# Causal linear attention: off-diagonal block replaced by an f32 state of the first 128 tokens, and key and value loads issued by the scalar engine

**Profile.** How to read it: one execution, slowest core, us unless ns; L and a number is a source line. 1 busy time by engine, 2 the same in 40 slices (tenths; PEclk the granted TensorE clock), 3 DMA queues, 4 the chain that set the end, 5 groups by cost and what they waited for, 6 DMA issues and landing times.

```text
span 1463.3 us, 38014 instructions
## 1 busy us (share of the span) xinstructions
PE 1102.0 (75%) x12716; PEld 819.0 (56%) x12716; DVE 1169.8 (80%) x2394; ACT 857.3 (59%) x1263; POOL 686.4 (47%) x806
## 2 busy tenths in 40 slices
PE   5777988888837994777666664988888888649980
PEld 4665766666625663564434443866666666426660
DVE  6876999999956885886787776879999999748885
ACT  3455877777734553455555552768777777625550
POOL 6520255555563664112766665200455545636661
PEclk9898999999968998778666765999999999859995
DMA  8901111111102332110221110001111111113326
GB/s 297 407 26 34 44 49 49 48 47 49 42 26 77 89 89 80 44 46 10 55 55 52 48 52 5 19 14 42 49 48 49 48 47 51 31 48 89 89 70 183
DMA packets 124874, 98.63 MB, mean 67 GB/s; under 512 B 41584, under 2 KB 116848, under 8 KB 124784
## 3 DMA queue, kind: packets, MB, share of 16 engines
q1 hardware_dynamic: 115696, 78.71, 18.3%
q0 software_dynamic: 9088, 18.76, 3.9%
HBM read 24.61 MB, written 40.94 MB: 45 GB/s over the span
## 4 chain that ended last, share of the span: by engine, by line
DVE 32%; issue 21%; PE 21%; ACT 10%; POOL 6%; DMA 5%; SPq 3%; DVEq 1%; ACTq 1%; POOLq 0%
DVE negm L917 6%; POOL ys L1324 4%; PE banks_n L278 3%; PE banks_t L296 3%; PE banks_t L403 3%; DMA kst<-k_all 2%; SPq L1415 2%; DVE p_lo L1127 2%; ACT pf L738 2%; DVE negm L921 2%; DVE x_all L879 2%; DVE pf L1134 2%; PE banks_n L383 2%; PE banks_n L379 2%; ACT p_hi L616 2%
## 5 line engine op out<-in xcount | busy, mean ns | idle before, releaser
L610 ACT ACTIVATE pf<-banks_t 128x1536 f32<-128x1536 f32 x128 | 185.6, 1450 | 121.4 <-PE banks_t L410 119.9
L929 DVE TENSOR_TENSOR p_lo<-pf,p_hi 128x1536 f16<-128x1536 f32 x128 | 223.9, 1749 | 3.8 <-ACT p_hi L627 3.7
L1324 POOL DMA_INDIRECT ys<-q_all,dest x156 | 151.0, 968 | 115.9 <-ACT q_all L744 91.0
L1286 POOL TENSOR_SCALAR rs<-mv 128x2 f32<-128x2 f32 x32 | 44.3, 1385 | 343.0 <-DVE mv L970 285.2
L1260 POOL DMA_INDIRECT xs<-n_all,slot x128 | 164.5, 1285 | 55.4 <-issue 37.6
L403 PE MATMUL banks_t<-qst,kst 128*128 128x512 f16 x480 | 186.2, 413 | 4.4 <-DVE pf L932 2.2
L627 ACT CAST p_hi<-pf 128x1536 f16<-128x1536 f32 x128 | 188.7, 1474 | 1.1
L917 DVE TENSOR_REDUCE negm<-banks_n 128x4 f16<-128x1024 f32 x128 | 156.0, 1219 | 27.3 <-PE banks_n L383 18.9
L410 PEld LDWEIGHTS banks_t<-ident,negm 128*128 128x128 f16 x1536 | 119.6, 99 | 77.7 <-issue 3.8
L410 PE MATMUL banks_t<-ident,negm 128*128 128x128 f16 x1536 | 150.1, 221 | 0.0
L427 PE MATMUL bank_pv<-v_hl,p_hi 128*128 128x17 f16 x1920 | 118.8, 172 | 19.9 <-POOL p_lo L1296 17.9
(11 more groups left out here) (200 smaller groups left out, 2956.2 us busy)
## 6 DMA issues: line engine op xcount, KB each, us to landing
xs<-qst SPq DMA_DIRECT2D x20, 975.0 KB, 25.7
qst<-q_all SPq DMA_DIRECT2D x384, 32.0 KB
kst<-k_all SPq DMA_DIRECT2D x96, 128.0 KB
q_all<-xs SPq DMA_DIRECT2D x78, 130.0 KB
pf<-ys SPq DMA_DIRECT2D x32, 256.0 KB, 3.0
v_hl<-v_all SPq DMA_DIRECT2D x96, 68.0 KB, 2.1
ys<-q_all,dest POOLq DMA_INDIRECT x156
n_all<-L_ffn_w SPq DMA_DIRECT2D x4, 512.0 KB, 7.6
```

Source lines behind the costliest of these rows:

```text
L610: nc.scalar.activation(pf[:, g % 2, :, :, :].rearrange(flat), banks_t[:, :, :].rearrange("p a b -> p (a b)"), ACT.Exp, scale=HD ** -0.5).t ...
L929: nc.vector.tensor_tensor(lo, pf[:, g % 2, :, :, :].rearrange(flat), hi, ALU.subtract)\
L1324: nc.gpsimd.indirect_dma_start(ys, bass.IndirectOffsetOnAxis(ap=dest[:, t % YB, h:h + 1], axis=0), y_out[:, t % YB, h, :], None).then_inc( ...
```

**Timings so far.**

| | us |
|---|---|
| median of 3 runs (lowest, highest) | 1456.41 (1456.19, 1460.93) |
| the profiled execution | 1465.03 |
| its span, first to last instruction | 1463.3 |
| linear front, 590 to 684 | 94 |
| linear core, 684 to 898 | 214 |

**Task.**

```python
def _L0_attn_ref(x, Wq, Wk, Wv, Wo):          # x: layer-normed, 16 x 256 x 128; 16 heads of 8 channels
    ...
    q = jax.nn.elu(q) + 1.0
    k = jax.nn.elu(k) + 1.0
    kv = jnp.einsum('blhd,blhe->blhde', k, v)
    kv_cumsum = jnp.cumsum(kv, axis=1)
    k_cumsum = jnp.cumsum(k, axis=1)
    out = jnp.einsum('blhd,blhde->blhe', q, kv_cumsum)
    denom = jnp.clip(jnp.einsum('blhd,blhd->blh', q, k_cumsum), 1e-06, None)
    out = out / denom[..., None]
    return out.reshape(Bx, Lx, HIDDEN) @ Wo.T
```

**Patch.** Three things change, in the linear phase alone.

1. **The off-diagonal block goes.** The products are made for the two diagonal blocks only. In the front, new steps build per batch an f32 state of the first 128 tokens: PE transposes the keys (`front_keys`), ACT copies them (`keys_out`), PE multiplies them by the values and a column of ones (`front_state`), DVE keeps each head's own block (`state_own`, with a constant mask `own`), PE multiplies the second half's queries by it (`front_carry`), and ACT stores the result (`carry_out`). In the core, `values` starts each half of the heads with one f32 matmul that brings the stored result in. `qk_f` gets two buffers, so `qk_exp` waits for the step before the last, and for `front_carry` of the batch whose buffer it takes.
2. **The mask moves from GpSimd to PE, ACT and DVE.** A bf16 matmul of 512 columns adds a huge negative number to the masked entries of each block; ACT's rounding becomes a Relu, and DVE's remainder takes the maximum with 0 first. GpSimd has no work left in the linear core. The banks are used as three pairs in turn.
3. **ACT issues the key and value loads** of the next batch in the linear core; SP keeps the query loads. The loops are written out for three iterations, or peeled, where the turn of the banks asks for it.

```diff
+            def front_keys(ph, b, buf):
+                pe.wait_ge(ph["full_in"], b + 1)
+                if not (isinstance(b, int) and b == 0):
+                    pe.wait_ge(ph["carry_in"], b)
+                nc.tensor.transpose(k_turned, qk_f[:, buf, 1, 0:P], ident[:, :]).then_inc(ph["k_turn_done"], 1)
+            def front_state(ph, b, buf):
+                pe.wait_ge(ph["k_nat_in"], b + 1)
+                nc.tensor.matmul(state_sum.rearrange("p h d -> p (h d)"), k_nat[:, buf, :],
...
+            def front_carry(ph, b, buf):
+                pe.wait_ge(ph["state_in"], b + 1)
+                nc.tensor.matmul(carry_sum.rearrange("p a d -> p (a d)"), qk_f[:, buf, 0, P:2 * P],
...
+            def front_step(ph, b, buf, first=False, last=False, second=False):
                 front_v(ph, b)
                 front_qk(ph, b)
+                if not (ph["soft"] or first or second):
+                    front_carry(ph, b - 2, buf)
                 if not last:
                     front_turn(ph, b + 1)
                 if not first:
+                    if not ph["soft"]:
+                        front_keys(ph, b - 1, 1 - buf)
                     front_spread(ph, b - 1, 1 - buf)
+                    if not ph["soft"]:
+                        front_state(ph, b - 1, 1 - buf)
...
+            def products(ph, b, g, place):
+                pe.wait_ge(ph["qk_loaded"][g // 2], ph["n"] * (LOADS * B) + LOADS * (b + 1))
+                if not (isinstance(b, int) and b == 0 and g < 3):
+                    pe.wait_ge(ph["exped"], ph["n"] * (S * B) + b * S + g - 2)
+                for c in range(2):
+                    nc.tensor.matmul(banks[:, 2 * place + c, :], kst[:, g, c * P:(c + 1) * P],
+                                     qst[:, g, :, c * P:(c + 1) * P], start=True, stop=False, skip_group_check=True)
+                    ins = nc.tensor.matmul(banks[:, 2 * place + c, :], identb[:, :],
+                                           maskt[:, :, :].rearrange("p a b -> p (a b)"), start=False, stop=True,
...
-            def qk_exp(ph, b):
+            def qk_exp(ph, b, buf):
                 sc.wait_ge(ph["qk_done"], ph["n"] * B + b + 1)
-                if not (isinstance(b, int) and b == 0):
-                    sc.wait_ge(ph["qk_out"], b)
+                if not (isinstance(b, int) and b < 2):
+                    sc.wait_ge(ph["qk_out"], b - 1)
+                    sc.wait_ge(ph["carry_done"], b - 1)
...
+                if early and not second:
+                    carry_out(ph, b - 2)
                 if early:
+                    keys_out(ph, b - 1, 1 - buf)
                     spread_out(ph, b - 1, range(early))
...
-                    nc.scalar.copy(parts_of(ph, g)[0].rearrange(flat),
-                                   (banks_t if g % 2 else banks_n)[:, :, :].rearrange("p a b -> p (a b)"))\
+                    nc.scalar.activation(parts_of(ph, g)[0][:, 0:2, :, :].rearrange(flat),
+                                         banks[:, 2 * place:2 * place + 2, :].rearrange("p a b -> p (a b)"), ACT.Relu)\
...
+            def state_own(ph, b):
+                ve.wait_ge(ph["state_done"], b + 1)
...
             def front_step(ph, b, buf, first=False, last=False, before_last=False):
+                if not ph["soft"] and b >= 2:
+                    state_own(ph, b - 2)
                 v_low(ph, b)
```

More of the change, by code:

```diff
@@ L191, in build @@
         ys = nc.dram_tensor("ys", [2 * CAP + NTI * TS, P], F32).ap()
[L193 to L197, removed]
+        mx = mx_bank
+        psum = [banks[:, n, :] for n in range(6)]
         x_turned = psum[4:6]
@@ L321, in front @@
                 front_step(ph, B - 1, 1, last=True)
+                if not ph["soft"]:
+                    front_carry(ph, B - 2, 0)
+                    front_keys(ph, B - 1, 1)
                 front_spread(ph, B - 1, 1)
+                if not ph["soft"]:
+                    front_state(ph, B - 1, 1)
+                    front_carry(ph, B - 1, 1)
+                    pe.wait_ge(ph["carry_in"], B)
                 pe.wait_ge(ph["act_spread"], ph["n"] * (3 * B) + 3 * B)
@@ L445, in iteration @@
                         back_turn(ph, b - 1)
[L446 removed]
+                    if ph["soft"]:
+                        turned(ph, b, g)
+                    else:
+                        products(ph, b, g, (turn + g) % 3)
                     if g < 2 and place > 0:
@@ L600, in front, with exps @@
                 front_step(ph, B - 1, 1)
+                if not ph["soft"]:
+                    carry_out(ph, B - 2)
+                    keys_out(ph, B - 1, 1)
                 spread_out(ph, B - 1)
-            def exps(ph, b, g):
+                if not ph["soft"]:
+                    carry_out(ph, B - 1)
+            def exps(ph, b, g, place=0):
                 sc.wait_ge(ph["turned"], ph["n"] * (S * B) + b * S + g + 1)
@@ L689, in iteration @@
                         p_high(ph, b - 1, S - 1)
-                    exps(ph, b, g)
+                    exps(ph, b, g, (turn + g) % 3)
+                    if not ph["soft"] and g % 2 and not last:
+                        next_k(ph, b, g // 2)
                     if ph["soft"] and g == 1 and place > 1:
@@ L694, in iteration @@
                         pv_read(ph, b - 1, 1)
+                        if not ph["soft"]:
+                            next_v(ph, b - 1, 1)
                     if ph["soft"] and g == 2 and place > 1:
@@ L700, in iteration @@
                         pv_read(ph, b, 0)
+                        if not ph["soft"] and not last:
+                            next_v(ph, b, 0)
             def attention(ph):
@@ L1422, in next_v @@
             def next_v(ph, b, hf):
+                if not ph["soft"]:
+                    return
                 sy.wait_ge(ph["pv_done"], ph["n"] * (S * B) + b * S + 2 * hf + 2)
```

231 lines of the change are left out of this document (148 added, 83 removed).

**Outcome.** The edit saved 3.1% of the run time.

The changed kernel takes **1410.7 us** (median of 4) where the kernel before takes 1457.8: ratio 0.9689, 95% interval 0.9655 to 0.9722. The prediction of 1418 (1396 to 1448) held. Two things in its working did not: the core came out shorter than its sum, and the moved loads, said to be worth nothing, are worth 14 to 19 us here.

A forecast was written before the change was run, and what follows sets the result against it. The linear core was taken as bound by a chain repeating every 13.04 us, the front as paced by DVE. Core -58 and front +20 gave -38, taken from the median of 1456.4: 1418 us, range 1396 to 1448.

The forecast's parts named there:

- Core, -58: Linear core: a batch falls from 13.1 to 9.5 us, over 16 batches saving 58 us (ends 13 and 69).
- four fifths of the time at the upper level: Core clock: 0.8 of the time at 2.4 GHz (batch 8.8), 0.2 at 1.2 GHz (12.3), giving 9.5 us.
- A batch that slows becomes denser and should get the clock back: Core, PE: share of the batch 75% at full clock, 92% at half, so a slow batch should regain the clock.
- Division 3.2 to 1.36: Linear core, DVE: the division takes 3.2 us with GpSimd's selections beside it, 1.36 without.
- Loads on ACT, 0: Core: moving key and value loads from SP saves nothing; a key load left there is late but covered.
- cover of 1.8: Core: PE waits 1.8 us per batch for the division's transpose anyway, hiding late loads; without it, 11 us.
- ACT's issues, nothing on the chain: Core, ACT: four issues, 2.5 us a batch, add nothing to the chain; up to 40 us if all exposed.
- rival 5: Core: ACT's four loads hold up the roundings for 2.5 us a batch; 1458 us, chance 0.05.
- Front, +20: Linear front: added state steps and the state made after the additions cost 20 us (ends 12 and 39).
- rival 1: Core and front: PE never falls to 1.2 GHz; -69 + 12 = -57, 1400 us, chance 0.12.
- Rivals 2 to 5: Loads pacing 1434 (0.10); slow front clock 1437 (0.08); slow core clock 1482 (0.07); ACT held by issues 1458 (0.05).
- Rival 2: Core: loads land later and set the pace, a batch of 10.5 us; 1434 us, chance 0.10.

The follow-up runs named there:

- late_division: Changed kernel with two idle DVE additions, read by nobody, put in front of the division in the linear core; 1436.0 us, ratio 0.9835.
- turn_late: own_first with PE's transpose of the last batch's context moved behind the products of group 3; 1381.4 us, ratio 0.9468.
- pool_load: Changed kernel with idle GpSimd selections added in the linear core, over columns nobody reads; 1439.0 us, ratio 0.9850.
- loads_on_sp: Changed kernel with the linear core's key and value loads issued by the sync engine again; 1429.3 us, ratio 0.9783.
- act_loads_before: Kernel before with only the linear core's key and value loads moved to ACT; 1460.9 us, ratio 0.9996.
- own_first: Changed kernel with state_own placed ahead of the additions of the odd steps, not behind them; 1401.5 us, ratio 0.9596.
- mask_on_pool: Changed kernel with the mask back on GpSimd's selections and no mask matmuls on PE; 1450.5 us, ratio 0.9937.
- late_division_half: Changed kernel with one idle DVE addition in front of the division in the linear core; 1432.7 us, ratio 0.9820.

**Why the prediction was right, and where it was not.**

- **Core, -58: right in sign and in the main mechanism, too small.** It came out at -71.1, beyond the better end of -69. Two sizes were off. The chain at the full clock is 8.30, not 8.8: its PE part is 4.69 where my terms (0.86, 0.7, 0.86, 0.25, 0.35, 0.86, 0.42, 0.6, 0.3) made 5.2. And "four fifths of the time at the upper level" came out as a clock of 0.95, where four fifths would give 0.90; the mean batch is 142.3 / 16 = 8.9 for 9.5.
- **"A batch that slows becomes denser and should get the clock back": wrong.** late_division slowed the batch, and its clock went to 0.84 and stayed there. What brought the clock down there is that PE waits longer for the division: about 2.0 us in late_division, where every full batch falls, against 0.82 to 1.34 in the changed kernel, where three of 14 do, and 0.47 in turn_late, where none does. The length of the wait isn't all of it: in the changed kernel the batch at 792.98 fell to 0.83 behind a wait of 0.86, and the one at 810.94 kept 1.00 behind the same. What decides there stays open. That wait was in the prediction, but as a cover that costs nothing; it is also what keeps the clock in play.
- **Division 3.2 to 1.36: right** (1.37, and 3.25 with the hand-over when the mask is put back). Its worth was undercounted: with it goes PE's longer wait, and in late_division and pool_load 0.6 to 0.7 us of it cost 2.1 a batch. The 16 us that the two halves save together and neither alone are no measure of this, since loads_on_sp doesn't have them.
- **Loads on ACT, 0: wrong for this kernel, right for the one before.** What failed is "zero as well" for a key load left on SP. The cover of 1.8 was right: PE's waits for queries and for the division come to 1.74 a batch (0.66 and 1.08, or 0.88 and 0.86). But the prediction compared it with one key load, 1.3 late, and SP's 8.4 only with the batch of 13.1. SP needs 9.64 with the gaps between its issues, and the batch came to 8.3; then the lateness adds up from batch to batch, SP paces the core, and the move is worth 14 us by the ratios (19 in the core). The price without the cover, 11, was nearer. The Trainium skill ("DMA: Bandwidth & Descriptors", Issuing engines are not separate DMA queues) holds that issuing from several engines saves only the sequencer's time, usually small beside the transfer: act_loads_before agrees, with nothing saved, and in loads_on_sp that time isn't small, 14 us for four of twelve issues.
- **ACT's issues, nothing on the chain: right**, with less room than the 1.8 of rival 5 suggests. Two more issues a batch cost 10 us.
- **Front, +20: right, 22.2.** From `v_low` of step 0 to that of step 12 it grew by 16.5 (predicted 15), in the steps after by 1.8 (predicted 4), at the end by 3.9 (predicted 1.3). The cause named, the state behind the additions, is shown by own_first for 9.3 of it. For the other 13 it isn't settled which of the added steps holds what.
- **The rivals.** Of rival 1 the core's amount came true, but by a shorter chain and not by a clock that never falls, and the front didn't. Rivals 2 to 5 didn't come. Rival 2's wait is in the trace: PE waits 11.7 us in all for queries, at most 0.9 a time but for two batches (2.29 and 1.65), and the chain runs only over those two and one of 0.53 at the core's start; the others lie under the wait for the division, as predicted.

The predicted sum of -38 thus missed 13 us of gain in the core and 2 of loss in the front, and the rest, which no edit touches, added 2.5: -46.5, where the two profiles have -46.4.

**What to carry to other kernels.**

Price a wait of PE twice: by its length, and by what the matmuls behind it cost if the clock falls behind it; here 0.7 us of later division cost 2.1, and filling a wait of about 1 us with products, one step moved, took 15 us from the core. A cover, or a queue with time to spare, belongs to the period it was computed for: after a change that shortens the period, compute every engine's and every queue's load again, gaps included. When an operation is moved in an order by hand, ask what stands behind its result on the other engines: `state_own` itself takes 0.3 us, and its place cost 9.

**What the hardware showed that was not expected.**

- DVE is lengthened by GpSimd only in some operations. In mask_on_pool the two operations on `pv_sb`, in SBUF, went from 176 and 424 ns to medians of 810 and 1247, and the last of the division, on two tiles in SBUF, from 424 to 930, while the remainder, which reads PSUM, took 1.22 us in both kernels, and the reciprocal 340. The Trainium skill ("SBUF — State Buffer", SBUF: two separate sides) has DVE and GpSimd share one pair of ports, held for a whole instruction, which only some DVE operations need, those with two SBUF inputs among them; the second and the last of these operations have two and agree. The first has one, and no run here shows why it is lengthened.
- The clock in late_division_half stayed at one of two rhythms for several batches in a row (8.64 us at 1.00; 9.96 at 0.83, or 10.0 to 10.1 from transpose to transpose), with the same program and the same work.
- An issue of a DMA on ACT (0.5 to 0.8 us) was free only as far as an operation was running on ACT beside it: with a second issue in a row behind one rounding, the next operations waited 0.54 to 0.57.
